# Expert results stored block by block and fetched by token, with fixed blocks for every expert

### What is the reference?

```python
x = x + adj @ (layernorm(x) @ W.T + b)                 # GNN
xf = layernorm(x)
top, idx = top_k(xf @ Wr + br, 2); gates = softmax(top)
combine = zeros(T, E).at[arange(T)[:, None], idx].add(gates)
for e in range(64):
    h = relu(xf @ W1[e] + b1[e])                       # 128 -> 256
    out = out + combine[:, e:e + 1] * (h @ W2[e] + b2[e])   # 256 -> 128
x = x + out
```

### What does the change do?

- Block e, for e below 64, is expert e's own; further blocks follow for experts with over 128 rows. There are 127 blocks instead of 128, and the weights of the first 64 depend on no routing.
- Weights have 50 homes instead of 32. 19 are loaded during GNN chunks 4 to 6, 31 into the adj slots as the last chunk releases them; the other 77 as earlier blocks end.
- The rows carry neither gate nor destination. GpSimd scatters them straight from `xln`, which holds all tokens now; ScalarE's copies of them are gone.
- Each four blocks' results go to `y_dram` by one plain DMA on SyncE's queue, which also carries the weights.
- When the blocks that can hold a chunk's rows are stored, GpSimd fetches its results by token tile, 8 indirect DMAs for a chunk, 64 in all; the 128 indirect scatters of results are gone. VectorE multiplies by the gates while it adds.
- No indirect DMA has `bounds_check`. Loops are unrolled.

```diff
-BLOCKS = (N * K + E * (P - 1)) // P + 1
-TURN = 32
+OVER = (N * K - 1) // P
+BLOCKS = E + OVER
+TURN = 50
+IN_ADJ = 31
+WB_SLOTS = TURN - IN_ADJ
+QUADS_BY = [-(-(E + (c + 1) * K * CHUNK // P - 1) // QUAD) for c in range(OUTS)]
+ROWS_BY = [min(q * QUAD, BLOCKS) * P for q in QUADS_BY]
+SUM_AT = [94 + 11 * c for c in range(3)]
+SUM_AFTER = {at + 2 * q: (c, q) for c, at in enumerate(SUM_AT) for q in range(TPC)}
...
+            def store_y(q):
+                blocks = min(QUAD, BLOCKS - QUAD * q)
+                sp.wait_ge(y_ready, QUAD * q + blocks)
+                s = q % QUADS
+                sp.dma_start(yv[q, :, 0:blocks, :], y_sb[:, s * QUAD:s * QUAD + blocks, :]).then_inc(y_out[s], 16)
...
+            for n in range(TURN, BLOCKS + TURN):
+                if n < BLOCKS:
...
+                    sp.wait_ge(y_done, n - TURN + 1)
+                    load_weights(n, n if i < 0 else experts[i % LOOKUP])
+                done = n - TURN + 1
+                if done % QUAD == 0 or done == BLOCKS:
+                    store_y((done - 1) // QUAD)
...
-                            in_=rows_sb[:, k, t, :], in_offset=None, bounds_check=ROWS - 1,
-                            oob_is_err=False).then_inc(dispatched, 16)
-            for n in range(BLOCKS):
-                m = n % YRING
-                pool.wait_ge(y_ready, n + 1)
-                pool.indirect_dma_start(
-                    out=pair_out[:, :], out_offset=bass.IndirectOffsetOnAxis(ap=y_to[:, m:m + 1], axis=0),
-                    in_=y_sb[:, m, :], in_offset=None, bounds_check=K * N - 1, oob_is_err=False).then_inc(y_out[m], 16)
+                            in_=xln[:, t, :], in_offset=None).then_inc(dispatched, 16)
+            pool.wait_ge(dispatched, 16 * K * TILES)
+            for c in range(OUTS):
+                for s in range(QUADS):
+                    pool.wait_ge(y_out[s], 16 * (QUADS_BY[c] // QUADS + (s < QUADS_BY[c] % QUADS)))
+                for t in range(c * TPC, (c + 1) * TPC):
+                    for k in range(K):
+                        pool.indirect_dma_start(
+                            out=y_of[k][:, t, :], out_offset=None, in_=y_dram[0:ROWS_BY[c], :],
+                            in_offset=bass.IndirectOffsetOnAxis(ap=slot_of[:, k, t:t + 1], axis=0)).then_inc(pairs_in[c], 16)
...
+            def copy_y(n):
+                y = n % YRING
+                if y % QUAD == 0 and n >= YRING:
+                    dve.wait_ge(y_out[y // QUAD], 16 * (n // YRING))
+                dve.wait_ge(y_done, n + 1)
+                dve.tensor_copy(y_sb[:, y, :], bank[4 + n % 2][:, 0:D]).then_inc(y_ready, 1)
+            def finish_tile(c, q):
...
+                for k in range(K):
+                    last = dve.scalar_tensor_tensor(x_sb[:, t, :], y_of[k][:, t, :], gates[:, k, t:t + 1], x_sb[:, t, :],
+                                                    ALU.mult, ALU.add)
...
-                rstep(dve.tensor_copy(room_n[:, :], room_i[:, 1, :]))
+                rstep(dve.tensor_scalar(room_n[:, :], room_i[:, 1, :], float(P), None, ALU.max))
```

More of the change, by code:

```diff
@@ L37 @@
 G_LAG = 2 * GROUP
-BLOCKS = (N * K + E * (P - 1)) // P + 1
-TURN = 32
+OVER = (N * K - 1) // P
+BLOCKS = E + OVER
+TURN = 50
 YRING = 16
-RINGS = TURN // YRING
 QUAD = 4
 QUADS = YRING // QUAD
-WB_SLOTS = 10
+LOADS = -(-BLOCKS // QUAD)
+IN_ADJ = 31
+WB_SLOTS = TURN - IN_ADJ
 LOOKUP = 8
-ROWS = BLOCKS * P
-RW = D + 2
+ZEROINGS = 8
+ZERO_IN = 3
+ROWS = LOADS * QUAD * P
 WCOLS = HID + HID // P * D + HID // P
-C_ID, C_TRI, C_IOTA, C_DEST, C_BLK = 0, P, 2 * P, 2 * P + E, 2 * P + E + K * TILES
+C_ID, C_TRI, C_IOTA, C_BASE, C_BLK = 0, P, 2 * P, 2 * P + E, 2 * P + 2 * E
 C_COLS = C_BLK + 1
-TURNS = BLOCKS // TURN
 PAIRS = 2
 LATE = OUTS - 2 * PAIRS
[L56 to L67, removed]
+QUADS_BY = [-(-(E + (c + 1) * K * CHUNK // P - 1) // QUAD) for c in range(OUTS)]
+ROWS_BY = [min(q * QUAD, BLOCKS) * P for q in QUADS_BY]
+assert QUADS_BY[-1] == LOADS and BLOCKS <= P
+BIAS_AT = [8 + 14 * i for i in range(LATE)]
+SUM_AT = [94 + 11 * c for c in range(3)]
+SUM_AFTER = {at + 2 * q: (c, q) for c, at in enumerate(SUM_AT) for q in range(TPC)}
+assert max(SUM_AFTER) < BLOCKS
 def gnn_moe(nc, x, adj_t, adj_tail, w_t, b, w_router, b_router, w_experts, b2, consts, out):
@@ L166, in gnn_moe, with weights @@
         hid_t = sb("hid_t", [P, 2, HID // P, P])
-        y_sb = h_sb
-        y_to = sb("y_to", [P, YRING], U32)
+        y_sb = sb("y_sb", [P, YRING, D])
+        zeros = y_sb[:, 0:QUAD, :].rearrange("p u d -> p (u d)")
         adj_flat = adj_sb[:, :, :, :].rearrange("p s c n -> p (s c n)")
[L172 to L183, removed]
+        slot_cols = CPS * CHUNK
+        assert IN_ADJ * WCOLS <= SLOTS * slot_cols
+        y_of = (h_sb, xln)
+        def weights(n, a, b):
+            m = n % TURN
+            if m < WB_SLOTS:
+                return wb[:, m, a:b]
+            at = (m - WB_SLOTS) * WCOLS
+            return adj_flat[:, at + a:at + b]
         tail_sb = adj_sb[:, :, :, :].rearrange("p s c n -> p s (c n)").rearrange("p s (c n) -> p s c n", n=TAIL * P)
@@ L217, in gnn_moe @@
         y_done, y_ready = sem("y_done"), sem("y_ready")
-        y_out = [sem(f"y_out{s}") for s in range(YRING)]
+        y_out = [sem(f"y_out{s}") for s in range(QUADS)]
         pairs_in = [sem(f"pairs_in{i}") for i in range(OUTS)]
-        f_step, stored = sem("f_step"), sem("stored")
+        f_half, f_step, stored = sem("f_half"), sem("f_step"), sem("stored")
         block = ctx.enter_context(nc.Block())
@@ L241, in _, with load_weights, load_chunk @@
                 sp.dma_start(b2_sb[half * E:(half + 1) * E, half, :], b2).then_inc(router_w_in, 16)
-            rows_z = rows_dram.ap().rearrange("(z p r) c -> z p (r c)", p=P, r=16)
-            def load_chunk(j, zero_part):
+            def load_weights(n, expert):
+                if isinstance(expert, int):
+                    w_from = w_experts[expert, :, :]
+                else:
+                    w_from = w_experts[bass.ds(expert, 1), :, :].rearrange("o p c -> p (o c)")
+                sp.dma_start(weights(n, 0, WCOLS), w_from).then_inc(wb_in[n % TURN], 16)
+            rows_z = rows_dram.ap().rearrange("(z p a r) c -> z p a (r c)", z=ZEROINGS, p=P, r=QUAD)
+            def load_chunk(j, zeroing, early):
                 for s in range(SLOTS):
@@ L248, in load_chunk @@
                         "o p c n -> p (o c) n")).then_inc(adj_in[s], 16)
-                    if zero_part is not None and s % 2 == 1 and s < 7:
-                        z = zero_part * 3 + s // 2
-                        if z < rows_z.shape[0]:
+                    if zeroing is not None and s % 2 == 1 and s // 2 < ZERO_IN:
+                        z = zeroing * ZERO_IN + s // 2
+                        if z < ZEROINGS:
                             if z == 0:
                                 sp.wait_ge(zeros_set, 1)
[L255 to L260, removed]
+                            sp.dma_start(rows_z[z], zeros.rearrange("p (a c) -> p a c", a=1).to_broadcast(
+                                [P, ROWS // (ZEROINGS * P * QUAD), QUAD * D])).then_inc(rows_zeroed, 16)
+                    if early is not None and early * SLOTS + s < WB_SLOTS:
+                        load_weights(early * SLOTS + s, early * SLOTS + s)
+            for j in range(1, WHOLE):
+                load_chunk(j, j - 1 if j <= ZERO_IN else None, j - 1 - ZERO_IN if j > ZERO_IN else None)
             for c in range(2):
@@ L278, in store @@
             def store(c):
                 ts = slice(c * TPC, (c + 1) * TPC)
-                sp.wait_ge(f_step, SUM_PARTS * (c + 1))
+                sp.wait_ge(f_step, TPC * (c + 1))
                 sp.dma_start(ov[:, ts, :], x_sb[:, ts, :]).then_inc(stored, 16)
[L284 to L287, removed]
+            for n in range(WB_SLOTS, TURN):
+                sp.wait_ge(adj_used, SLOTS * WHOLE + ((n - WB_SLOTS + 1) * WCOLS - 1) // slot_cols + 1)
+                load_weights(n, n)
@@ L288, in load_turn @@
+            sp.wait_ge(experts_known, 1)
+            experts = None
+            for n in range(TURN, BLOCKS + TURN):
+                if n < BLOCKS:
+                    i = n - E
+                    if i >= 0 and i % LOOKUP == 0:
                         _, experts = nc.values_load_multi_w_load_instructions(
-                            expert_row[0:1, bass.ds(n, LOOKUP)], engines=[mybir.EngineType.SP], min_val=0, max_val=E - 1,
+                            expert_row[0:1, n:n + min(LOOKUP, BLOCKS - n)], engines=[mybir.EngineType.SP], min_val=0, max_val=E - 1,
@@ L290, in load_turn @@
                             skip_runtime_bounds_check_because="VectorE compares them with E as it makes them")
[L291 to L306, removed]
-            for c in range(OUTS):
[L308 to L311, removed]
@@ L312, in _ @@
-            for c in range(stores, OUTS):
+                    sp.wait_ge(y_done, n - TURN + 1)
[3 more added lines that the diff above has]
```

(175 more changed lines are left out.)

87 lines of the change are left out of this document (17 added, 70 removed).

### Where does the old version spend its time?

One profiled execution on the slowest core, in us unless ns is written; L12 is line 12 of the kernel. 1 busy time (PEld: TensorE's weight loads), 2 busy tenths in 40 slices (PEclk: granted clock), 3 DMA queues, 4 the chain that ended last, 5 costly groups with the idle time before them and its releaser, 6 DMA issues.

```text
span 468.8 us, 8059 instructions
## 1 busy us (share of the span) xinstructions
PE 409.6 (87%) x2112; PEld 283.1 (60%) x2112; DVE 239.3 (51%) x1081; ACT 143.6 (31%) x379; POOL 191.3 (41%) x198
## 2 busy tenths in 40 slices
PE   3799999999999999999999657999998988879620
PEld 2455444444444544445587535999997878869610
DVE  6572136436365362663676873465564454439521
ACT  3222220131201312012122221466564545526400
POOL 1000000004716024060244412577777777777771
PEclk9899999999999999999999955899999999989955
DMA  7999999999989889788822993799999999935333
GB/s 216 411 380 425 424 371 421 384 383 358 347 322 310 287 298 336 292 303 289 291 103 58 379 352 92 229 333 366 365 363 337 307 305 289 271 103 154 106 91 112
DMA packets 69646, 135.54 MB, mean 289 GB/s; under 512 B 8555, under 2 KB 41863, under 8 KB 60400
## 3 DMA queue, kind: packets, MB, share of 16 engines
q1 hardware_dynamic: 46576, 118.18, 70.7%
q10 hardware_dynamic: 16896, 8.52, 6.9%
q0 software_dynamic: 6144, 8.50, 5.1%
HBM read 116.06 MB, written 23.27 MB: 297 GB/s over the span
## 4 chain that ended last, share of the span: by engine, by line
PE 67%; DMA 12%; DVE 7%; issue 6%; POOL 5%; SPq 2%; POOLq 0%; ACT 0%; DVEq 0%
PE acc L716 35%; DMA pair_out<-h_sb,y_to 8%; PE bank L848 7%; PE bank L858 7%; PE acc L736 6%; POOL pair_out L338 4%; PE acc L813 3%; PE bank L841 2%; PE bank L759 2%; DMA adj_sb<-adj_t 2%; DMA adj_sb<-pair_out 1%; SPq L228 1%; PE bank L729 1%; PE bank L753 1%; PE bank L747 1%
## 5 line engine op out<-in xcount | busy, mean ns | idle before, releaser
L716 PE MATMUL acc<-adj_sb,h_sb 128*128 128x512 f32 x384 | 169.7, 594 | 0.0
L329 POOL DMA_INDIRECT dispatched_rows<-rows_sb,slot_of x64 | 63.7, 995 | 218.5 <-DMA dispatched_rows<-zeros 107.4
L338 POOL DMA_INDIRECT pair_out<-h_sb,y_to x128 | 125.3, 979 | 49.3 <-issue 26.3
L716 PEld LDWEIGHTS acc<-adj_sb,h_sb 128*128 128x128 f32 x384 | 71.1, 190 | 80.4 <-issue 80.4
L684 DVE TENSOR_SCALAR h_sb<-bank,xb 128x128 f32<-128x128 f32 x128 | 44.8, 350 | 43.8 <-PE bank L858 42.0
L415 ACT ACTIVATE hid_t<-bank,adj_sb 128x128 f32<-128x128 f32 x120 | 37.5, 363 | 30.0 <-PE bank L848 28.1
L848 PE MATMUL bank<-xb_t,adj_sb 128*128 128x128 f32 x240 | 37.1, 277 | 1.7 <-DVE xb_t L657 1.4
L657 DVE COPY xb_t<-bank 128x128 f32<-128x128 f32 x128 | 36.2, 283 | 4.7 <-PE bank L841 4.3
L841 PE MATMUL bank<-cst,xb 128*128 128x128 f32 x128 | 35.6, 280 | 1.8 <-DMA xb<-dispatched_rows 1.8
L858 PE MATMUL bank<-adj_sb,hid_t 128*128 128x128 f32 x240 | 37.0, 277 | 0.0
L736 PE MATMUL acc<-adj_sb,h_sb 128*128 128x512 f32 x64 | 33.3, 618 | 2.7 <-DMA adj_sb<-adj_t 2.7
(11 more groups left out here) (125 smaller groups left out, 487.0 us busy)
## 6 DMA issues: line engine op xcount, KB each, us to landing
adj_sb<-adj_t SPq DMA_DIRECT2D x56, 1024.0 KB, 8.0
adj_sb<-w_experts SPq DMA_DIRECT2D x60, 257.0 KB, 4.5
wb<-w_experts SPq DMA_DIRECT2D x40, 257.0 KB, 4.5
dispatched_rows<-zeros SPq DMA_DIRECT2D x8, 1040.0 KB, 11.1
xb<-dispatched_rows ACTq DMA_DIRECT2D x32, 260.0 KB
adj_sb<-adj_tail SPq DMA_DIRECT2D x8, 1024.0 KB, 5.5
zeros<-w_experts SPq DMA_DIRECT2D x16, 257.0 KB, 4.4
adj_sb<-pair_out SPq DMA_DIRECT2D x16, 256.0 KB, 3.4
```

Source lines behind the costliest of these rows:

```text
L329: pool.indirect_dma_start(out=rows_dram[:, :], out_offset=bass.IndirectOffsetOnAxis(ap=slot_of[:, k, t:t + 1], axis=0), in_=rows_sb[:, k, ...
L338: pool.indirect_dma_start(out=pair_out[:, :], out_offset=bass.IndirectOffsetOnAxis(ap=y_to[:, m:m + 1], axis=0), in_=y_sb[:, m, :], in_off ...
L716: last = pe.matmul(bank_acc[:, :], h_sb[:, c, :], adj_sb[:, s, i, :], start=(c == 0), stop=(c == TILES - 1))
```

### How fast was the old version?

| what | value |
|---|---|
| median of the runs | 469.32 us |
| the profiled execution: span | 468.8 us |
| busy: PE / DVE / ACT / POOL | 409.6 / 239.3 / 143.6 / 191.3 us |
| 50 to 100 us: PE busy, DMA rate | 50.00 us, 392 GB/s |
| 150 to 200 us: PE busy, DMA rate | 50.00 us, 297 GB/s |
| 300 to 350 us: PE busy, POOL busy, DMA rate | 50.00 us, 38.12 us, 350 GB/s |
| 350 to 400 us: PE busy, POOL busy, DMA rate | 44.00 us, 38.05 us, 310 GB/s |
| 440 to 469 us: PE busy, POOL busy, DMA rate | 3.90 us, 14.94 us, 118 GB/s |

### What was predicted before the run?

GpSimd was taken to bound the expert stage: first rows at 289.4 us, 72 blocks by 366, fetches from 370 to 452, landing, sum and store to 459, a little off for 458 us; 8 times in 10 between 445 and 470.

### Did it help?

The edit saved 1.2% of the run time.

The changed kernel takes 463.68 us (median of four runs, 462.81 to 465.13) against 469.40 us (median of four): a ratio of 0.9878, 95% interval 0.9849 to 0.9907, or 5.7 us less. The profiled execution took 463.61 us and its trace spans 461.8 us; what lies outside the span, 1.8 us, is in every time and in no trace. The profiled execution of the kernel before took 470.55 us, 1.2 us over its median, so the two spans lie further apart (7.0 us) than the medians.

The account below looks back on a forecast made before the run.

Parts of the forecast that it names:

- took off 1 us for the bound: Whole kernel: without the index bound a fetch may get cheaper, so a little was taken off 459, giving 458 us.
- the half per cent that the forecast called no change: Whole kernel: a time within 0.5% was given chance 0.11, faster by over 0.5% 0.80, slower 0.09.
- GpSimd bounds the stage: Expert stage: GpSimd, not TensorE, sets the end; 128 scatters take 164 us, a block takes TensorE about 1.02 us.
- 64 fetches in a row after 72 blocks: Expert stage, GpSimd: fetches begin at 370 us, after chunk 0's 72 blocks are stored; at 1.28 us each they end at 452.
- a store of results lands in 3.5 us: Expert stage: a store takes about as long as the load of pairs, 3.5 us, so fetches begin at 370, after 366.
- the load of pairs: A load in the kernel before, 3.5 us, taken as the measure for a store of results.
- the sum: From first rows at 289.4 us through 366, 370 and 452 to 459; a little taken off for 458.
- The way to no gain that was named: Expert stage: stores queue behind 77 weight loads, fetches begin some 12 us late, end is 471 us; no separate chance given.
- the bound may make a fetch cheaper: GpSimd's fetches: without the bound possibly cheaper than 1.28 us; at 0.98 us the end would be near 443.
- routing and dispatch keep their lengths: Before the expert stage: GNN, routing and dispatch keep their lengths, VectorE's chain nearly the same; first rows land at 289.4 us.
- Blocks at 1.02 us, 72 of them by 366 us: Expert stage, TensorE: from 289.4 us, 72 blocks at 1.02 us and about 3 us for slow first ones give 366.
- The end of 7.1 us after the last fetch: Kernel's end: last landing 2.1 us, then sum and store, 4.2 us before and perhaps 5 now, from 452 to 459.

### Why was the prediction right in its path and 5.7 us low?

**The main cause.** GpSimd's indirect DMAs set the end before and after. Halving those after the blocks, from 128 at 1.29 us to 64 at 1.26, shortens their run by 84.5 us (163.7 us from the first start to the last before, 79.2 after), and nearly all of it came back as a wait: a scatter could start 5.4 us after the first block, a fetch only when 72 blocks are done and stored, 88.4 us after it. From the first block to the start of the last indirect DMA it is 169.0 us before and 167.6 after. With half of the fetches left out the kernel took 443.3 us instead of 463.7, which shows that their run is what ends last. The measured gain is in large part the missing index bound: with bounds put back on the indirect DMAs the kernel took 467.9 us, 1.9 us under the kernel before. With the bounds and an early look-up of the blocks' experts, which the change had also dropped, both put back, it took 468.8 against 470.0. By the ratios, 0.9954 - 0.9878 = 0.0076 of 469.6, about 3.6 of the 5.7 us hang on the bound, give or take 2; the trace with the bounds back shows 3.1 us of it in 63 steps between fetches, which are 1.305 us with a bound and 1.256 without.

**That the kernel gets faster: right, but in good part by luck.** The forecast expected some 10 us, nearly all from having half as many indirect DMAs after the blocks, and took off 1 us for the bound. The new order with the bounds and the look-up back is worth 1.2 us (0.1 to 2.4), within the half per cent that the forecast called no change. What carried the kernel past it is the bound, which the forecast all but left out, and the look-up, which it didn't name (0.8 us by the time, too little to be told from nothing).

**That GpSimd bounds the stage, and that 64 fetches in a row after 72 blocks take the place of 128 scatters: right.** Fetches were forecast from 370 to 452 us and ran from 374.9 to 454.9.

**That a store of results lands in 3.5 us, like the load of pairs: a term that failed in the sum.** The store of blocks 68 to 71 was issued at 368.07 us and the first fetch started at 374.85, 6.8 us later. The load of pairs of 3.5 us came at the end, when little else moved (118 GB/s in the last 29 us before, 335 GB/s from 286 to 372 us after); the stores go through one queue with the weights. Without the 77 later weight loads the median store landed in 2.3 us instead of 5.2 and the first fetch came 3.1 us sooner after the first block. The way to no gain that was named, stores behind the weight loads, was thus real, but it cost about 3 us and not 12.

The Trainium skill's page "DMA: Bandwidth & Descriptors", section "Issuing engines are not separate DMA queues", says that DMAs of all issuing engines end up on the same 16 DMA engines and interleave there. The two landings, 5.2 and 2.3 us for the same 256 KB, fit with transfers that share the DMA engines, but weights and stores are both SyncE's here, so no run tests that part of it which is on different issuing engines. The same page of the Trainium skill, section "Anatomy of one DMA", gives about 2.0 us plus bytes / 436e3 for a DMA of GpSimd's path, an estimate of 2.6 us for 256 KB. The store here is SyncE's, and it came to 2.3 us with the weight loads out and twice that beside them.

**That the bound may make a fetch cheaper: right, and set too small.** The sum took 1.28 us, the scatter's pace, for a fetch; it was 1.256 without a bound and 1.305 with one. With the bounds put back the last fetch started 3.9 us later (457.94 against 454.00 us), and 3.1 us of that are the steps between fetches.

**That routing and dispatch keep their lengths: not quite.** The first block came 3.1 us sooner, 0.6 us of which were there when the last whole chunk's routing began. Leaving out the early look-up, for which VectorE waited in the middle of routing, is 1.5 us of that by the trace of a kernel that has it back; that kernel's time, 464.5 us, can't be told from 463.7. The missing bounds are another 0.6 us by the trace of the kernel with bounds, and the rest stays open. Loading 19 weights under the GNN is no part of it: with them loaded after it the kernel took 462.5 us.

**Blocks at 1.02 us, 72 of them by 366 us: right in the pace, 4.7 us too short in the sum.** The 72nd result was copied at 367.6 us, 81.3 us after the first rows landed; the sum had 76.6. Four of the blocks carry pieces of the bias sums, and their results came 1.80 to 1.87 us after the one before, some 3.3 us more in all, for which the sum had no term. This is the largest miss of the sum, and the earlier start hid 3.1 us of it: the 366 us came out close by luck.

**The end of 7.1 us after the last fetch: right in size, in part by luck.** It was 461.8 - 454.9 = 6.9. The 2.1 us of the last landing are counted from the start of the instruction in the profile and were added to the end of the fetches, 1.3 us too much; the landing, counted in the same way, was 2.5 us, and sum and store took 5.3 us instead of 5.

**A slip of bookkeeping.** The sum, 459, was made in the trace's time, and an execution's time is 1.8 us longer than its span. With 454.9 for the fetches' end (2.9 us later than forecast), 6.9 us after it and these 1.8, the sum is 463.6.

### What carries over to other kernels?

Before halving the work of the engine that ends last, ask when the new work can begin: work that can only start late in the stage lies at its end, and the wait for it can take back what halving saved. Price a transfer by a row from the traffic it will meet, not from a quiet stretch, and look at what shares its queue. Check a gain against each thing that the change dropped beside its main idea, here the index bounds. Where one engine issues a long row of indirect DMAs, a small cost in each, such as an index bound, counts as many times as there are in the row.

### What did the hardware show that was not expected?

An index bound made a fetch of 128 rows 50 ns longer on GpSimd (1001 against 951 ns) and a scatter of 128 rows only 14 ns (1002 against 988).

TensorE's pace didn't change when the DMA rate fell from 361 to 123 GB/s beside it: 50.00 us busy of 50 and 434 matmuls in both, from 300 to 350 us.
